# A metaformer block on eight cores: x loaded by chunk, the attention weights in two transfers, the tables issued later, one filler matmul fewer

**Profile.** One profiled execution on the slowest core, in us unless ns is written; L12 is line 12 of the kernel. 1 busy time (PEld: TensorE's weight loads), 2 busy tenths in 40 slices (PEclk: granted clock), 3 DMA queues, 4 the chain that ended last, 5 costly groups with the idle time before them and its releaser, 6 DMA issues.

```text
span 41.8 us, 842 instructions; the slowest of 8 cores (41.1 to 41.8 us)
## 1 busy us (share of the span) xinstructions
PE 38.2 (91%) x283; PEld 28.6 (68%) x284; DVE 26.3 (63%) x100; ACT 19.5 (47%) x49; POOL 17.8 (43%) x37
## 2 busy tenths in 40 slices
PE   2999999998999999999998999999999999999700
PEld 1332365995876777775444889844899999999600
DVE  1856767459939997950317389785630688997510
ACT  0085055368397239793730089205395435533000
POOL 4940949930000599999999300091039200000000
PEclk9999999999999999999999999999999999999999
DMA  0089589889993000000000000000000000000011
GB/s 0 2 200 61 171 207 207 133 308 261 241 364 132 0 0 16 0 0 0 0 0 0 8 0 0 0 0 0 0 16 0 0 0 0 0 0 0 0 49 45
DMA packets 1715, 2.53 MB, mean 61 GB/s; under 512 B 480, under 2 KB 1472, under 8 KB 1712
## 3 DMA queue, kind: packets, MB, share of 16 engines
q1 hardware_dynamic: 1520, 2.33, 21.2%
q10 hardware_dynamic: 192, 0.16, 3.9%
HBM read 2.39 MB, written 0.10 MB: 60 GB/s over the span
## 4 chain that ended last, share of the span: by engine, by line
PE 85%; DVE 7%; issue 1%
PE ps L629 18%; PE ps L850 12%; PE ps L718 6%; PE ps L807 6%; PE ps L733 5%; PE ps L838 5%; PE ps L724 4%; PE ps L708 4%; PE ps L841 3%; PE ps L839 3%; PE ps L667 3%; PE ps L660 3%; DVE kq_part L456 2%; PE ps L790 2%; PE ps L741 1%
## 5 line engine op out<-in xcount | busy, mean ns | idle before, releaser
L629 PE MATMUL ps<-const-bfloat16-1.0 128*128 128x512 bf16 x22 | 8.3, 515 | 0.8 <-PEq L965 0.8
L850 PE MATMUL ps<-w_sb,hid 128*128 128x96 f32 x48 | 6.6, 269 | 0.0
L394 ACT ACTIVATE hid<-ps 128x256 f32<-128x256 f32 x12 | 4.5, 384 | 3.7 <-PE ps L841 3.7
L850 PEld LDWEIGHTS ps<-w_sb,hid 128*128 128x128 f32 x48 | 6.1, 191 | 0.0
L629 PEld LDWEIGHTS ps<-const-bfloat16-1.0 128*128 128x128 bf16 x23 | 3.0, 132 | 3.9 <-issue 3.0
L347 ACT ACTIVATE probs<-ps 128x512 f32<-128x512 f32 (+1 forms) x10 | 4.5, 513 | 2.4 <-PE ps L724 2.4
L475 DVE TENSOR_REDUCE row_max<-ps 128x4 fp32r<-128x1024 f32 x4 | 4.7, 1220 | 0.8 <-PE ps L708 0.8
L838 PE MATMUL ps<-t_hi,w_hi 97*128 97x256 f32 x12 | 4.2, 352 | 0.0
L304 POOL TENSOR_TENSOR w_lo<-w_sb,w_hi 97x384 fp32r<-97x384 f32 x4 | 4.0, 1001 | 0.3
L839 PE MATMUL ps<-t_hi,w_lo 97*128 97x256 f32 x12 | 3.3, 280 | 0.0
L841 PE MATMUL ps<-t_lo,w_hi 97*128 97x256 f32 x12 | 3.2, 281 | 0.0
(11 more groups left out here) (155 smaller groups left out, 80.3 us busy)
## 6 DMA issues: line engine op xcount, KB each, us to landing
w_sb<-in_w SPq DMA_DIRECT2D x1, 672.0 KB, 6.8
w_sb<-in_w SPq DMA_DIRECT2D x1, 576.0 KB, 7.6
upc_sb<-in_upc SPq DMA_DIRECT2D x1, 248.0 KB, 6.1
b_sb<-in_b SPq DMA_DIRECT2D x1, 192.0 KB, 7.5
choose_b<-in_choose SPq DMA_DIRECT2D x1, 112.0 KB, 3.6
wts<-in_qkv ACTq DMA_DIRECT2D x1, 108.0 KB, 4.2
small_sb<-in_small SPq DMA_DIRECT2D x1, 103.7 KB, 3.6
out<-acc SPq DMA_DIRECT2D x2, 48.0 KB, 1.5
```

The costliest lines, as they stand in the source:

```text
L394: nc.scalar.activation(hid[:, n, :], bank(UP[n % len(UP)])[:, 0:TOK], ACT.Gelu).then_inc(hid_done, 1)
L629: nc.tensor.matmul(bank(k)[:, 0:blocks * P], ones(P), ones(blocks * P), start=True, stop=True)
L850: ins = nc.tensor.matmul(bank(Y[e][c])[:, C * c:C * c + C], hid[:, n, P * c:P * c + P], w2_sb[:, n, :], start=(j == 0 and (c == 0 or Y[e][ ...
```

**Old kernel.**

| What | Value |
|---|---|
| time, median of 3 runs | 43.81 us |
| the profiled execution's own time | 43.63 us |
| its span, slowest of 8 cores | 41.8 us (cores 41.1 to 41.8) |
| TensorE busy | 38.2 us, 91% of the span |
| VectorE / ScalarE / GpSimd busy | 26.3 / 19.5 / 17.8 us |
| chain that ended last | TensorE 85%, VectorE 7%, issue 1% |
| filler matmuls (L629) | 18% of that chain |
| DMA | 1715 packets, 2.53 MB |

**Reference program.**

```python
x = x + conv_block(layernorm(x, eps=1e-6))
#   coarse attention on window means -> each window's top 4 of 16 windows
#   fine attention within those windows; upsampled coarse output through a 3x3 depthwise conv
#   z = 0.5*xn + 0.5*yo -> 3x3 depthwise conv -> 96x96 pointwise
t = t + moe(layernorm(t, eps=1e-5))
#   gate: softmax over 4 experts, top 2 kept and renormalized
#   expert: gelu(t @ w1 + b1) @ w2 + b2, hidden size 384
```

**Patch.** x is kept in its token order in memory, and each of the two queues loads one chunk (128 rows of 384 bytes) with a semaphore of its own. VectorE waits for each chunk separately. The QKV weights are two tensors and two transfers on ScalarE's queue. SyncE waits for chunk 1 of x before it issues the table `ind` and all that follow. TensorE runs one filler after the first variance instead of two.

```diff
-WARM_START, WARM_EPS, WARM_RSTD, ... = 9, 2, 1, ...
+WARM_START, WARM_EPS, WARM_RSTD, ... = 9, 1, 1, ...
...
-        wts = sb("wts", [C, 3 * C])
-        wv = wts[:, 2 * C:3 * C]
+        wts = sb("wts", [C, 2 * C])
+        wv = sb("wv", [C, C])
...
-        x_tok = x.rearrange("p (c d) -> p c d", c=CHUNKS)
+        x_tok = x.rearrange("(c p) d -> p c d", p=P)
...
         def _(sp):
-            sp.dma_start(xs[0:HALF, :, :], x_tok[0:HALF]).then_inc(x_in, 16)
+            sp.dma_start(xs[:, 0, :], x_tok[:, 0, :]).then_inc(x_in[0], 16)
             sp.dma_start(cst[:, :], consts).then_inc(cst_in, 16)
+            sp.wait_ge(x_in[1], 16)
             sp.dma_start(ind_b[:, :], ind).then_inc(ind_in, 16)
...
         def _(act):
-            act.dma_start(xs[HALF:P, :, :], x_tok[HALF:P]).then_inc(x_in, 16)
-            act.dma_start(wts[:, :], qkv).then_inc(qkv_in, 16)
+            act.dma_start(xs[:, 1, :], x_tok[:, 1, :]).then_inc(x_in[1], 16)
+            act.dma_start(wts[:, :], qk).then_inc(qk_in, 16)
+            act.dma_start(wv[:, :], wv_from).then_inc(v_in, 16)
...
-            act.wait_ge(qkv_in, 16)
+            act.wait_ge(qk_in, 16)
...
-            dve.wait_ge(x_in, 32)
             for c in range(CHUNKS):
+                dve.wait_ge(x_in[c], 16)
                 nc.vector.bn_stats(stats[:, c, :], xs[:, c, :]).then_inc(stats_done, 1)
...
-            pe.wait_ge(qkv_in, 16)
+            pe.wait_ge(qk_in, 16)
...
+            pe.wait_ge(v_in, 16)
             for c in range(CHUNKS):
-                nc.tensor.matmul(bank(VPROJ)[:, C * c:C * c + C], t_all[:, P * c:P * c + P], wv, ...)
+                nc.tensor.matmul(bank(VPROJ)[:, C * c:C * c + C], t_all[:, P * c:P * c + P], wv[:, :], ...)
```

More of the change, by code:

```diff
@@ L53 @@
 ACT_STEP = (1, 7)
-WARM_START, WARM_EPS, WARM_RSTD, WARM_TURN, WARM_HEAD, WARM_MAP, WARM_NORM, WARM_NORM_LAST, WARM_ROUND = 9, 2, 1, 1, 1, 1, 5, 2, 1
+WARM_START, WARM_EPS, WARM_RSTD, WARM_TURN, WARM_HEAD, WARM_MAP, WARM_NORM, WARM_NORM_LAST, WARM_ROUND = 9, 1, 1, 1, 1, 1, 5, 2, 1
 TAPS_A = P // NWIN
@@ L76, with metaformer_image @@
 ROW_PAD = 112
-def metaformer_image(nc, x, consts, ind, choose, upc, upb, qkv, small, w1, w2, b2, out):
+def metaformer_image(nc, x, consts, ind, choose, upc, upb, qk, wv_from, small, w1, w2, b2, out):
     ctx = ExitStack()
@@ L193, in metaformer_image @@
         WARM_FIRST, WARM_LATER = 7, 5
-        x_in = sem("x_in")
+        x_in = [sem(f"x_in_{c}") for c in range(CHUNKS)]
         cst_in, ind_in, choose_in, upc_in, upb_in = sem("cst_in"), sem("ind_in"), sem("choose_in"), sem("upc_in"), sem("upb_in")
-        qkv_in, small_in = sem("qkv_in"), sem("small_in")
+        qk_in, v_in, small_in = sem("qk_in"), sem("v_in"), sem("small_in")
         w1_in, w2_in, b2_in = sem("w1_in"), sem("w2_in"), sem("b2_in")
@@ L694, in _ @@
             pe.wait_ge(t_copied, 1)
+            pe.wait_ge(v_in, 16)
             for c in range(CHUNKS):
-                nc.tensor.matmul(bank(VPROJ)[:, C * c:C * c + C], t_all[:, P * c:P * c + P], wv, start=True, stop=True).then_inc(v_psum, 1)
-            nc.tensor.matmul(bank(VPROJ)[0:NWIN, VC_AT:VC_AT + C], pooled[:, :], wv, start=True, stop=True).then_inc(vc_psum, 1)
+                nc.tensor.matmul(bank(VPROJ)[:, C * c:C * c + C], t_all[:, P * c:P * c + P], wv[:, :], start=True, stop=True).then_inc(v_psum, 1)
+            nc.tensor.matmul(bank(VPROJ)[0:NWIN, VC_AT:VC_AT + C], pooled[:, :], wv[:, :], start=True, stop=True).then_inc(vc_psum, 1)
             def head_rows(h):
@@ L951, in _shared @@
         "upb": upb,
-        "qkv": np.asarray(inputs["L0_conv_qkv_w"]).T,
+        "qk": np.asarray(inputs["L0_conv_qkv_w"])[:2 * C].T,
+        "wv_from": np.asarray(inputs["L0_conv_qkv_w"])[2 * C:].T,
         "small": small,
@@ L965 @@
     nc = bacc.Bacc("TRN2", target_bir_lowering=False, num_devices=1)
-    images = np.asarray(inputs["x"]).reshape(CORES, CHUNKS, P, C).transpose(0, 2, 1, 3).reshape(CORES, P, CHUNKS * C)
+    images = np.asarray(inputs["x"]).reshape(CORES, TOK, C)
     shared = {f"in_{n}": np.ascontiguousarray(a) for n, a in _shared(inputs).items()}
-    x = nc.dram_tensor("in_x", (P, CHUNKS * C), F32, kind="ExternalInput").ap()
+    x = nc.dram_tensor("in_x", (TOK, C), F32, kind="ExternalInput").ap()
     args = [nc.dram_tensor(n, a.shape, mybir.dt.from_np(a.dtype), kind="ExternalInput").ap() for n, a in shared.items()]
```

**Forecast.** The prediction took TensorE's instruction order, starting with twelve fillers, to bound the kernel until about 7 us. One filler fewer (about 0.2 us) and earlier x (up to 0.43 us) summed to 0.2 to 0.4 off 43.81: 43.5 us, range 43.1 to 43.9.

**After the run.** The edit hardly moved the run time (-0.46%).

The kernel after takes 43.65 us (median of 20 runs, 43.21 to 43.88), against 43.81 us before (20 runs). The ratio is 0.9954, with a 95% interval of 0.9936 to 0.9973: 0.20 us less (the medians alone differ by 0.16 us). Forecast were 43.5 us and 0.2 to 0.4 us less.

A forecast was written before the change was run, and what follows sets the result against it.

The forecast's parts named there:

- TensorE's instruction order bounds the head, and the fillers are on the chain: Until about 7 us TensorE's instruction order, not data alone, binds; the chain of waits starts with twelve fillers, 5.28 us.
- One filler frees 0.43 us, of which 0.2 us can be taken with x where it is, because xn then ends the wait: Ahead of TensorE's first pooling product: one filler fewer frees about 0.43 us, about 0.2 us usable with x landing at 3.44.
- x of chunk 0 lands within 0.2 us of today; 256 rows of 384 bytes may cost 0 to 0.3 us: Load of x: chunk 0 lands within 0.2 us of today; smaller rows, 384 bytes instead of 768, cost 0 to 0.3 us.
- The rest, up to the full 0.43 us, needs x earlier: At TensorE's entry: gain beyond about 0.2 us, up to 0.43 us, requires x earlier; chunked load starts chunk 0's statistics separately.
- w_hi would be next; Q and K alone land sooner: w_hi, made at 5.57 us, becomes the next limit if the pipeline came 0.4 us earlier; Q and K alone, 72 KB, land sooner.
- the sum: Whole kernel: 0.2 to 0.4 us off 43.81, so 43.5 us.
- The tables land about 1.5 us later; no wait is expected: Held-back tables land about 1.5 us later; window table, used at 8.46, near 7.3, chooser also in time; no wait.

**Why the prediction came out as it did.**

The main cause of the measured 0.20 us (43.81 to 43.65 us, ratio 0.9954) is the filler matmul that was taken away, which is worth about 0.2 us of the time. With it alone removed and the old loads kept, the kernel took 43.67 us (ratio 0.9962); with the new loads alone, 43.88 us (0.9999, 0.9963 to 1.0036, so a gain of up to 0.16 us isn't excluded). The filler's price came out alike four times: 0.17 us in the old loads, 0.20 us in the new ones (0.9999 less 0.9954), 0.18 us where x was early and nothing waited for the constants, and 0.23 us for each of four more. The first and the last are clear of zero by themselves (0.04 to 0.28 us, and 0.15 to 0.31 us); the two between are differences of ratios whose intervals are wider than they are. "Entry" below is TensorE's first weight load that reads xn, the normalized x, and "first projection" the first matmul of Q and K.

Point by point:

- **TensorE's instruction order bounds the head, and the fillers are on the chain.** Held, for the cores that set the time. In a kernel with the new loads, the filler put back, the identity made on the chip and the window means left out, TensorE's entry still stood at 5.49 us on the slowest core, although its data had been ready since 4.63 us.
- **One filler frees 0.43 us, of which 0.2 us can be taken with x where it is, because xn then ends the wait.** At the entry this held: with the filler alone removed, the entry stood 0.11 or 0.12 us behind xn on all eight cores, and on the two slowest at 5.20 and 5.29 us, where a slow core before has 5.43. What it lacked is the clock, and so 0.43 us is the mis-sized term: it is the filler's price at 1.2 GHz. TensorE's clock steps to 2.4 GHz at a moment that differs from core to core (about 3.7 to 6.3 us in one execution, with the same fillers from the same start), and these runs don't show it to move with what is queued. On a core where the step comes late, a filler less moves the entry by up to 0.43 us, but then that much more of the real work runs at half clock. The profiles show it: a slow core before entered at 5.43 us and had its first projection at 7.16; two late cores after entered at 5.00 and 5.08 us and had it at 6.93 and 7.08, as the work between took 1.93 and 2.00 us instead of 1.73 (1.31 us on a core with an early step). What is left is the filler's 512 columns at full clock, 0.21 us. Four more fillers, counted so, should cost 0.85 us; they cost 0.92. For the filler taken from the old loads the two accounts, the wait for xn and the clock, give the same 0.2 us and aren't told apart; the four added fillers, with xn ready at 4.43 us and the entry at 6.52 on the slowest core, fit the clock alone.
- **x of chunk 0 lands within 0.2 us of today; 256 rows of 384 bytes may cost 0 to 0.3 us.** Wrong in size, and the smaller rows cost nothing that shows. The first statistics began 0.67 us earlier (3.51 to 2.84 us, means of 8 cores). Before, VectorE waited for the later of two transfers, which landed 2.74 us after issue (mean); after, the later of two landed at 2.26 us, and chunk 0, the only one waited for, at 2.09. Holding the tables back had no part in it: with the tables issued at once the statistics began at 2.86 us.
- **The rest, up to the full 0.43 us, needs x earlier.** This step failed. x came earlier and the rest didn't reach the time. With the new loads alone the fastest core's span fell by 0.40 us (41.06 to 40.66), the slowest core's by 0.11 us (42.00 to 41.89), since a core with an early clock step has its fillers behind it and waits for data, and one with a late step waits for its fillers (in the kernel with the filler put back and the identity made on the chip, entries from 4.68 to 5.49 us; the profile of the new loads alone can't be read for it). The metric takes the slowest of eight. Beside that, the measured time exceeds the slowest span by 1.78 us with the old loads and 1.87 us with the new, on average: 0.09 us that no row of the traces places. Together: slowest span 42.00 to 41.71 us, less 0.29; outside of it 0.09 more; 0.20 us remain. So the new loads did shorten the slowest span, and what they gave was taken back outside of the spans.
- **w_hi would be next; Q and K alone land sooner.** Held, as far as it was seen: w_hi began at 5.32 us before and 4.85 us after (means of 8 cores), and was the last wait on no core of the profile after. With the tables issued at once it began at 5.87 us on one core and held the first projection there, with 1.25 us of idleness. The split of the weights wasn't tried alone.
- **What the sum left out: the constants.** They were there at 4.35 us before and at 4.80 us after (means of 8 cores), and in the profile after, 5 of 8 cores have them (identity and pooling matrix) as the last wait ahead of TensorE's entry, on the slowest core with 1.01 us of idleness. In that execution they did set the slowest core, whose first projection came at 7.32 us with 7.08 on the next. They look like the cause of the missing gain and aren't: with the identity made on the chip and the window means left out, the kernel took 43.64 us (0.9941, 0.9917 to 0.9965), the same within the intervals. Three of the five waits end where the fillers would have ended, one costs a fast core some 0.35 us, and the one of 1.01 us is a tail.
- **The tables land about 1.5 us later; no wait is expected.** Wrong in size: the window table landed at 5.46 us instead of 5.92, earlier and not later, and the chooser table at 7.01 instead of 6.43 (means of 8 cores). No wait came of it but on one core of eight. There the chooser table landed 5.0 us after issue, GpSimd's cast of it ran at 8.25 us (on the others it began from 6.32 to 7.09) and beside VectorE's mask, which took 0.60 us there and 0.29 to 0.35 us elsewhere. That core needed 35.03 us from the first projection to its end instead of 34.7, which is as much more as the mask took; nothing else was tried on it. It wasn't the slowest.

TensorE's step agrees with the Trainium skill, "TensorE: Matmul & The Clock Gate", in "Part 1: The HAM clock gate", which says of the window in which the monitor of TensorE's activity looks that it is free-running, and "it doesn't reset when your kernel starts". The trace agrees in the way it can: eight cores with one program and one start stepped up at moments 2.6 us apart.

What stays open: where the 0.09 us outside of the spans arise (one more transfer, one more tensor and two more semaphores all came with the new loads; they weren't tried apart; in the two kernels that made the identity on the chip the time beyond the span was 1.81 us, but there all starts 0.06 us later within the span), and why x lands earlier as 128 rows of 384 bytes on each queue than as 64 rows of 768, and why the constants land later. The moment of the clock's step was read from the spacing of fillers, since the profile's own clock column stays at full speed.

**What to carry to other kernels.**

Where the time is that of the slowest of several cores, ask of each wait whether it is the one on the slowest core: earlier data shortened the fastest core by 0.40 us, the slowest by 0.11, and the time by nothing that shows. Price filler and entry work near TensorE's clock step in columns, at full clock (512 columns, 0.21 us), not in the time they take in the trace at half clock (0.43 us), because work moved ahead of the step pays the difference, as long as the step doesn't move with it. And one profile of one core can name a culprit, as the constants here, that an experiment clears: compare all cores, and the spans of all executions, first.

**What the runs showed of the hardware.**

- The step from 1.2 to 2.4 GHz came at about 3.7 to 6.3 us on the eight cores of one execution, under identical back-to-back matmuls from 0.75 us on. The granted clock by core read 1.000 (one core 0.999) all the same.
- Two 48 KB loads as 128 rows of 384 bytes landed 1.9 to 2.7 us after issue; as 64 rows of 768 bytes, one of the two took 2.1 to 2.2 us and the other 2.4 to 3.3. Their issue took 0.38 to 0.41 us of the queue's engine instead of 0.54 to 0.58. The Trainium skill, "DMA: Bandwidth & Descriptors", in "Specifications", gives 512 bytes as the least size for line rate. In the landing of these small transfers no cost of the smaller rows shows.
- A load of 92 KB, issued at the same time on every core, took from 2.9 to 4.5 us to land, and from 2.5 to 4.5 us with the tables issued right behind it. Behind the old loads, issued 0.17 us later, it took 2.3 to 3.8 us.
- VectorE's mask operation took 0.60 us while GpSimd's cast ran beside it, and 0.29 to 0.35 us on the seven other cores, where the cast was over. The timeline of core 1 of the kernel after:

```profile
8.25 0.61 POOL L283 CAST chooser<-choose_b 112x512 fp32r<-112x512 bf16 x1 [2.60 <-DMA choose_b<-in_choose]
8.40 0.60 DVE L451 SCALAR_TENSOR_TENSOR mask<-chosen,cst 128x128 bf16<-128x128 f32 x1
```
